# One compare with broadcast inputs, or four compares with a pointer each, for the attention's one-hots of slots

**Trace summary.** The page is one execution under the profiler, slowest core; times in us unless marked ns, Lnnn a source line. Parts: engine busy times, 40 slices in busy tenths (PEclk is TensorE's granted clock), DMA queues, the critical chain, the costliest instruction groups (busy, mean ns, idle before and its releaser), DMA issues. The chain is left out here.

```text
span 1734.5 us, 41401 instructions
## 1 busy us (share of the span) xinstructions
PE 1383.9 (80%) x10402; PEld 1150.7 (66%) x10402; DVE 1378.6 (79%) x5526; ACT 982.0 (57%) x2708; POOL 922.6 (53%) x962
## 2 busy tenths in 40 slices
PE   2389599356479999999999999388888888888883
PEld 2133136255368888888888888377777777777773
DVE  5844634854259999999999999589999999999996
ACT  0000000000237888888888887468787878787785
POOL 2000000000077777777777777277777777777771
PEclk9655556555789999999999999799999999999997
DMA  0000000000034544444544545345555555555552
GB/s 24 3 3 2 0 0 2 7 2 3 9 88 122 126 124 124 126 123 124 126 124 123 126 122 122 93 96 142 134 144 137 142 139 141 138 140 145 136 143 64
DMA packets 115108, 160.14 MB, mean 92 GB/s; under 512 B 25570, under 2 KB 99880, under 8 KB 114994
## 3 DMA queue, kind: packets, MB, share of 16 engines
q1 hardware_dynamic: 85068, 111.89, 22.1%
q0 software_dynamic: 29760, 46.72, 14.7%
q10 hardware_dynamic: 198, 0.60, 0.1%
HBM read 119.60 MB, written 39.92 MB: 92 GB/s over the span
## 5 line engine op out<-in xcount | busy, mean ns | idle before, releaser
L1096 POOL DMA_INDIRECT a_dst_rows<-in_x,src_oth_i x464 | 462.2, 996 | 150.1 <-issue 150.1
L1377 POOL DMA_INDIRECT c_rows<-x_rows,edge_src x464 | 449.2, 968 | 170.8 <-issue 170.8
L804 POOL MEMSET deg_zeros<- 128x432 f16 x1 | 0.5, 457 | 385.6 <-POOLq L440 385.6
L332 PE MATMUL src_pM<-src_moved,src_hot_r 128*128 128x240 f16 x392 | 165.0, 593 | 47.9 <-DVE src_moved L292 47.9
L1530 PE MATMUL c_bank<-ident,c_own_s 108*96 108x108 f32 x928 | 112.4, 265 | 102.4 <-DVE c_hot L1456 56.5
L1533 PE MATMUL c_bank<-c_hot,c_rows 128*96 128x128 f32 (+3 forms) x928 | 181.2, 338 | 0.0
L1147 ACT ACTIVATE a_x1r<-a_hid,a_shift,a_rstd 108x96 f32<-108x96 f32 x464 | 177.3, 455 | 0.1
L1530 PEld LDWEIGHTS c_bank<-ident,c_own_s 108*96 108x96 f32 x928 | 94.6, 165 | 123.5 <-issue 123.5
L1456 DVE TENSOR_SCALAR c_hot<-quad_rows,edge_rel,c_rows 128x188 f32<-128x188 f32 x464 | 150.8, 387 | 30.2 <-DMA c_rows<-x_rows,edge_src 21.7
L1269 PE MATMUL a_pKV<-kv_w,a_dstT 96*128 96x192 f32 x928 | 171.5, 328 | 0.0
L1545 PE MATMUL c_bank<-lin_w,c_ownT 100*108 100x96 f32 x928 | 163.8, 258 | 0.0
(11 more groups left out here) (297 smaller groups left out, 3256.3 us busy)
## 6 DMA issues: line engine op xcount, KB each, us to landing
x_rows<-a_x1r SPq DMA_DIRECT2D x115, 168.8 KB
c_own<-x_rows SPq DMA_DIRECT2D x115, 168.8 KB
c_dinvr<-dinv_rows SPq DMA_DIRECT2D x116, 162.0 KB
a_own<-in_x SPq DMA_DIRECT2D x115, 162.0 KB
out<-c_res SPq DMA_DIRECT2D x115, 162.0 KB
a_lo_b<-lo_rows SPq DMA_DIRECT2D x116, 108.0 KB
a_dst_rows<-in_x,src_oth_i POOLq DMA_INDIRECT x464
c_rows<-x_rows,edge_src POOLq DMA_INDIRECT x464
```

The lines of the kernel that those rows point to most:

```text
L332: m = pe.matmul(to.rearrange("p (g c) -> p g c", c=c1_ - c0)[:, :, o:o + NEAR], hot_r[:, :, t - h * HALF], moved[k % 2][:, :, :, t - k * C ...
L1096: pool.indirect_dma_start(dst_rows[s][:, j, :], None, e.x[:, :], bass.IndirectOffsetOnAxis(ap=e.oth_i[:, b:b + 1], axis=0)).then_inc(d_row ...
L1377: pool.indirect_dma_start(rows[s][:, j, :], None, e.x1_rows[:, :], bass.IndirectOffsetOnAxis(ap=e.edge_src[:, b:b + 1], axis=0)).then_inc( ...
```

**Old kernel.**

| | before |
|---|---|
| time, median of 3 runs | 1734.41 us (1730.32 to 1736.9) |
| profiled execution: its time, its span | 1736.21 us, 1734.5 us |
| busy over the span: PE, DVE, ACT, POOL | 80%, 79%, 57%, 53% |
| 800 to 900 us, in the attention: PE, DVE, ACT, POOL busy | 98.09, 93.35, 81.86, 76.53 us |
| attention's gathers (L1096): count, mean | 464, 996 ns |
| convolution's gathers (L1377): count, mean | 464, 968 ns |

**Computes.**

```python
# layer 0, with rows = src, cols = dst
q = (embeds[rows] @ qW).reshape(e, HEADS, dh)
k = (embeds[cols] @ kW).reshape(e, HEADS, dh)
v = (embeds[cols] @ vW).reshape(e, HEADS, dh)
scores = jnp.clip(jnp.einsum('ehd,ehd->eh', q, k), -10.0, 10.0)
exp_s = jnp.exp(scores)
norms = jax.ops.segment_sum(exp_s, rows, num_segments=nvar)[rows]
w = exp_s / (norms + 1e-08)
res = jax.ops.segment_sum(w[:, :, None] * v, rows, num_segments=nvar).reshape(nvar, d)
# x = layernorm(x + embeds + res), then a graph convolution with degree norms,
# a skip matmul and mish, added to x, and a second layernorm
```

**Patch.** The compare that writes `hot` of a quad, one `tensor_tensor` over 128x432 elements whose inputs are both broadcast, becomes four `tensor_scalar` over 128x108 elements. Each compares the same row of node numbers with a pointer to one value per partition. The values written, the order of the stages and the semaphore counts stay.

```diff
             def select(u, s, h):
 
                 after(dve, s_acc, u, RING)
-                dve.tensor_tensor(hot[s][:, :, :], e.iota[:, 0:NPB].unsqueeze(1).to_broadcast([P, QUAD, NPB]),
-                                  by_src.lo[:, bass.ds(u * QUAD, QUAD)].unsqueeze(2).to_broadcast([P, QUAD, NPB]), ALU.is_equal).then_inc(s_hot, 1)
+                place = by_src.lo[:, bass.ds(u * QUAD, QUAD)]
+                for j in range(QUAD):
+                    m = dve.tensor_scalar(hot[s][:, j, :], e.iota[:, 0:NPB], place[:, j:j + 1], None, ALU.is_equal)
+                m.then_inc(s_hot, 1)
```

**Effect.** Run time went up by 1.0%.

The changed kernel takes 1752.16 us (median of 4 runs, 1749.69 to 1753.45) against 1733.79 us (median of 4, 1730.32 to 1736.9). The ratio is 1.0105, with a 95% interval of 1.0082 to 1.0127: slower by about 1%, or 18 us. The two profiled executions are 13.5 us apart (spans 1734.5 and 1748.0 us), so they show three quarters of it. The rest is the scatter of single executions: the profiled one of the kernel before took 1736.21 us, 2.4 us over its median, and the one after 1749.69 us, 2.5 us under its own.

What follows compares the result with a forecast made beforehand. The prediction took POOL as barely setting the attention's pace: at most 10 us gained on gathers, DVE's added 0.21 us per quad swallowed by idle time, waits adding some, so -7 to +2 us. It forecast 1732 us, range 1721 to 1746.

Steps and rivals of the forecast that it cites:

- What sets the pace: Attention: POOL barely sets the pace, 5.13 us per quad, idling 0.30 us before each gather, never held by its ring.
- What DVE would pay: DVE in the attention: four pointer compares hold it 0.72 us against about 0.51, 0.21 us more per quad.
- That DVE's idle time swallows this: Attention: DVE's idle of 0.34 us per quad absorbs the added 0.21 us (24 us if all counted), leaving hardly any.
- the rival named in the prediction: Attention: compares cost 0.25 us each, DVE paces at 5.28 us per quad, about 1752 us; slower by over 0.5%: 0.16.
- That pointer compares leave the gathers alone: Attention gathers on POOL: one started within four pointer compares took an undisturbed 0.94 us; change removes 10 us at most.
- That the old compare costs the gathers 0.09 us per quad: Attention gathers on POOL: old compare costs (0.47/1.25) x 0.23 = 0.09 us per quad on average, 116 x 0.09 in all.
- The forecast's own sum: Attention: old compare's gather cost removed, DVE lengthening swallowed; 5.07 to 5.15 us per quad, -7 to +2 us.
- The period: Attention: 5.13 us per quad before, from 78 gathers in 100 us; 5.07 to 5.15 us after.

**Why the prediction was wrong.**

The forecast was 1732 us, next to no change: 10 us at most gained on GpSimd's gathers, and a longer DVE that its own idle time swallows. Measured were 1752.16 us, 18 us over the kernel before.

The main cause of the 18 us: the four pointer compares, back to back, hold up the attention's indirect gathers on GpSimd for longer than the one broadcast compare did, and GpSimd's gathers set the pace of the attention. Their mean went from 996 to 1025 ns, which over 464 is 13.6 us, and the profiled span went from 1734.5 to 1748.0 us. Put between the four bn_stats of the same round, the same four compares gave 1730.88 us and a gather mean of 978 ns. Counted gather by gather, the broadcast compare held 61 of them for 9.4 us in all, and the four compares 113 for 25.5 us.

- **What sets the pace: right.** GpSimd issues the gathers with a fixed gap of 0.30 us and is never held by its buffers. That stays so after the change: 150.1 us of idle time ahead of the gathers in both.
- **What DVE would pay: right.** The forecast was that the compares hold DVE for 0.72 us per quad in place of 0.51. The trace after shows 0.74.
- **That DVE's idle time swallows this: right.** With a reduce behind the old compare that brings DVE's hold to the same 0.74 us, the kernel took 1733.12 us against 1733.14. So the rival named in the prediction, compares of 0.25 us each that make DVE the pacer at 5.28 us per quad and give 1752 us, met the measured time by accident: the compares take 0.185 us each, and DVE still idles 0.23 us per quad.
- **That pointer compares leave the gathers alone, so that the change removes the old compare's cost: wrong, and this is the step that failed.** It rested on one gather that started during the convolution's four compares and took 0.94 us. Those are not the same operation: each compares and then multiplies, with two pointers, and reads four strided rows. They start some 0.3 us apart, and one over 188 elements takes 0.40 us, where a plain compare over 192 with a constant took 0.25. In the trace before, 112 gathers began in one of them and were late by 0.022 us on average; after the change, 88 attention gathers began in one of the new compares and were late by 0.157 us. With a bn_stats between each two, 63 that began in a compare were late by 0.014 us, and 17 that began just ahead of the last compare waited for that one alone, 0.18 us each. So what a gather must wait for is the rest of an unbroken group, not of one instruction. One 0.25 us f32 tensor_scalar behind the old compare was enough to cost 10.8 us (1743.9 us).
- **That the old compare costs the gathers 0.09 us per quad, 10 us in all: right in size, and partly by luck.** It held 61 gathers for 9.4 us. The forecast took their starts as spread evenly, and they are not. A gather held by the two-input operation before the bn_stats is released at that operation's end, so the next one starts at a fixed point about 0.43 us into the old compare, with 0.16 us of it left: each of 46 such gathers lost only 0.036 us. Another 15 began 0.03 to 0.25 us ahead of the compare, waited through all of it and lost 0.52 us each. Many small waits and few long ones add up to about what an even spread gives. The same point 0.43 us in falls into the middle of the new group, and there 40 gathers lost 0.234 us each.
- **The forecast's own sum, with the new group priced like the old compare.** An estimate: the group blocks for 0.82 less 0.12, or 0.70 us, and (0.70/1.25) x 0.35 = 0.20 us per quad, 23 us in all, against 10 us for the old compare. That gives 13 us slower, and the profiled spans differ by 13.5 us. So this one missing term is most of the miss.
- **The period.** The forecast's 5.13 us per quad before came from 78 gathers counted in a window of 100 us, which includes those cut at the edges, and its 1.25 us between starts is that of undisturbed gathers. Over 500 us it is 5.19 us per quad, and 5.31 after. Both change the estimates by 1 to 4% and nothing in the argument.

The Trainium skill ("SBUF — State Buffer", SBUF: two separate sides) says that GpSimd and DVE lock a shared pair of ports, that a DVE operation in a two-port mode keeps GpSimd out, one with two SBUF inputs only where the GpSimd operation reads SBUF, and that during a two-port operation a DMA issued from GpSimd is held since its descriptors can't be written. "VectorE: DVE Perf Modes" of the Trainium skill (Mode 2×_2P) has f32 tensor_scalar from SBUF to SBUF run in the two-port mode; its table (The perf-mode tier table) gives tensor_reduce only the plain mode. The runs here agree: 10.8 us for the tensor_scalar filler and none for the reduce. They also show the gathers, whose row numbers lie in SBUF, held by a two-input operation: 1.22 us in place of 0.94. The first page speaks of the lock as held for one instruction; this case adds that a group of compares about 0.18 us apart acts as one. That the lock is handed from one compare to the next is the reading that fits, not something a row shows.

What stays open: of the 88 gathers that began in the new group, 65 waited until the whole group's end, but 22 were let through 0.11 us sooner, and no row says why. Further, 19 gathers after the change began 0.46 to 0.56 us ahead of the compares and lost 7.9 us; all of them ended with the last compare, as if a gather needed the ports a second time later in its run. The old two-input compare did not do this: 7 gathers with the same lead on it, in the kernel before and with the reduce filler, lost nothing. And which of their differences makes the convolution's compares milder was not tried. They hold gathers too, but one instruction at a time: 14 gathers that began 0.15 us into the first of the four lost 0.10 us, up to that compare's end, and went on while the second ran.

**What to carry to other kernels.**

Where GpSimd's indirect transfers set the pace, price a DVE change not only by its own time but by how long it keeps GpSimd out without a break: the longest unbroken run of f32 tensor_scalars from SBUF to SBUF and of operations with two SBUF inputs. Such a run can be broken with operations of another kind that are there anyway, which cost nothing here and took back 21 us. And check over all instances in a trace, and for the same kind of operation, whether two engines disturb each other: one pair of rows misled here, and the starts can be locked to each other, as the 46 at the same point of the compare show.

**What the runs showed of the hardware that was not expected.**

- Gathers of 128 rows take 0.94 us, and one that begins in a DVE operation with two SBUF inputs, or shortly ahead of it, ends later by the time from its start to that operation's end, less 0.12 us: with 0.40 us left it took 1.22 us, with 0.16 us left 0.98. 14 gathers that began 0.03 to 0.04 us ahead of the 0.59 us compare lost 0.50 us each, by the same rule.
- For four f32 tensor_scalars back to back the same holds of the whole group, 0.82 us: 5 gathers that began 0.03 to 0.04 us ahead of it lost up to 0.73 us.
- Four f32 compares over 108 elements with a pointer take 0.74 us of DVE, one over 432 elements with two broadcast inputs 0.51 us, so four starts cost more than the larger single operation.
- Two fillers on DVE, 0.23 us per quad that keeps GpSimd free and 0.17 us that doesn't: 0 us and 10.8 us on the kernel.
